# Attention inputs and encoder states split as they lie and turned by DMA transposes, in place of TensorE transposes

## The edit

The f16 parts of xn and enc_t are made where these lie, with sequence positions on the partitions, into new tiles x_s and enc_s. Each part (128 x 512 f16, 128 KB) is then written transposed into xT or encT by a DMA transpose that SyncE issues. xT and encT have two buffers each, chosen by the parity of the group, and the hardware loops take two groups per turn. The slots in which the parts are made differ from before; TensorE's transposes are gone, and the encoder states are loaded one group earlier.

```diff
-            xT = buf("xT", [P, 2, KC, GB * P], F16)
-            encT = buf("encT", [P, 2, KC, GB * P], F16)
+            x_s = buf("x_s", [P, GB, 2, H], F16)
+            enc_s = buf("enc_s", [P, GB, 2, H], F16)
+            xT = [buf(f"xT{i}", [P, 2, KC, GB * P], F16) for i in range(2)]
+            encT = [buf(f"encT{i}", [P, 2, KC, GB * P], F16) for i in range(2)]
...
-            def flips(g, n, nxt, last):
+            def splits(g, n, nxt, last):
...
                 if not crosses(g + 1):
-                    return [("x", g + 1, int(last))] if n == 2 else []
-                if opens(g + 1):
-                    return [("enc" if last else "x", g + 1, n - 2)] if n in (2, 3) else []
+                    first = 1 if isinstance(g, int) and g == 0 else 0
+                    return [("x", g + 1, n - first)] if n in (first, first + 1) and last else []
                 if last:
-                    return [("enc", g + 1, 0)] if n == 2 else []
-                return {0: [("x", g + 1, 0)], 2: [("x", g + 1, 1)], 3: [("enc", g + 1, 1)]}.get(n, [])
+                    return {0: [("enc", g + 1, 0)], 1: [("x", g + 1, 1)]}.get(n, [])
+                return {0: [("x", g + 1, 0)], 2: [("enc", g + 1, 1)]}.get(n, [])
+
+            def turns(g, n, nxt):
+
+                if not nxt:
+                    return {(gN - 1, 4): [("x", gN, 0), ("x", gN, 1)], (gN - 1, 6): [("x", gN + 1, 0)],
+                            (gN, 0): [("x", gN + 1, 1)]}.get((g, n), [])
+                return splits(g, n, nxt, False) + splits(g, n, nxt, True)
...
-                with engine.Fori(0, NG - 8) as i:
-                    g = Looped(i, 1, 2)
-                    for n in range(NS):
-                        slot(g, n, True, True, True)
+                with engine.Fori(0, (NG - 8) // 2) as i:
+                    for g in (Looped(i, 2, 2), Looped(i, 2, 3)):
+                        for n in range(NS):
+                            slot(g, n, True, True, True)
...
+                    def turn_x(g, b):
+
+                        if leads(g):
+                            sp.wait_ge(s["sc_done"], gN * GB)
+                        sp.wait_ge(s["xl_done"], at(g * GB + b + 1))
+                        sp.sem_inc(s["split_seen"], 1)
+                        for h in (HI, LO):
+                            sp.dma_start_transpose(x_cols(g, h, b), x_s[:, b, h]).then_inc(x_turned[b], 16)
+
+                    def turn_enc(g, b):
+                        sp.wait_ge(s["encl_done"], at((g - NG) * GB + b + 1))
+                        sp.sem_inc(s["split_seen"], 1)
+                        for h in (HI, LO):
+                            sp.dma_start_transpose(encT[half_of(g)][:, h, :, b * P:(b + 1) * P], enc_s[:, b, h]
+                                                   ).then_inc(enc_turned[b], 16)
...
-                        if n == 0 and cur and nxt and crosses(g + 1):
-                            load_enc(g + 1, 0)
-                            load_enc(g + 1, 1)
+                        if n == 3 and cur and nxt and crosses(g + 2) and not (isinstance(g, int) and g + 2 >= gN):
+                            load_enc(g + 2, 0)
+                            load_enc(g + 2, 1)
...
                         pass_piece(g, n)
+                        for what, k, b in turns(g, n, nxt):
+                            (turn_x if what == "x" else turn_enc)(k, b)
...
                     def keys(g, c):
                         if c == 0:
-                            pe.wait_ge(s["xTl_done"], at((g + 1) * GB))
-                            if crosses(g):
-                                pe.wait_ge(s["encTl_done"], at((g - NG + 1) * GB))
+                            for b in range(GB):
+                                pe.wait_ge(x_turned[b], at((g + 1) * 32))
+                                if crosses(g):
+                                    pe.wait_ge(enc_turned[b], at((g - NG + 1) * 32))
+                            if known(g, 1):
+                                pe.wait_ge(s["v_copied"], at((g - 1) * GB + 1))
...
-                    def flip(src, b, done):
-                        for kc in range(KC):
-                            last = nc.tensor.transpose(ps_c[:, kc], src[:, b, kc * P:(kc + 1) * P], ident[:])
-                        last.then_inc(s[done], 1)
...
-                            nc.scalar.copy(dst_t, ps_c[:]).then_inc(s[high], 1)
...
+                    def split_x(g, b):
+
+                        act.wait_ge(s["xn_done"], at(g * GB + b + 1))
+                        if known(g, 1):
+                            act.wait_ge(x_turned[b], at(g * 32))
+                        nc.scalar.copy(x_s[:, b, HI], xn[:, b]).then_inc(s["xh_done"], 1)
...
+                    def split_x(g, b):
+                        dve.wait_ge(s["xh_done"], at(g * GB + b + 1))
+                        nc.vector.tensor_tensor(x_s[:, b, LO], xn[:, b], x_s[:, b, HI], ALU.subtract
+                                                ).then_inc(s["xl_done"], 1)
...
@@ first product of the MLP, on TensorE
+                        if k == 0:
+                            for b in range(GB):
+                                pe.wait_ge(x_turned[b], 32 * (2 * NG + MB // GB))
```

More of the change, by code:

```diff
@@ L229, in xattn_layer @@
         stored = [sem(f"stored{b}") for b in range(GB)]
-        names = ("sc_done pt_done pv_done k_done q_done v_done o_done xT_done encT_done cT_done exp_done pT_copied "
-                 "k_copied q_copied v_copied xTh_done encTh_done cTh_done scaled mask_begun masked  inverted normal "
-                 "xTl_done encTl_done cTl_done stats_done aggr_done "
+        x_turned = [sem(f"x_turned{b}") for b in range(GB)]
+        enc_turned = [sem(f"enc_turned{b}") for b in range(GB)]
+        names = ("sc_done pt_done pv_done k_done q_done v_done o_done cT_done exp_done pT_copied "
+                 "k_copied q_copied v_copied xh_done ench_done cTh_done scaled mask_begun masked  inverted normal "
+                 "split_seen xl_done encl_done cTl_done stats_done aggr_done "
                  "rstd_done spread_out stats_seen xn_done centred eps_added y_done mask_ready res_ready")
@@ L297, in norms_ahead, with half_of @@
                 return not isinstance(g, int) or g + 2 <= gN + 1
-            def flips(g, n, nxt, last):
+            def splits(g, n, nxt, last):
                 if not nxt:
-                    inside = {(gN - 1, 4): (gN, 0), (gN - 1, 5): (gN, 1), (gN, 0): (gN + 1, 0), (gN, 1): (gN + 1, 1)}
+                    inside = {(gN - 1, 0): (gN, 0), (gN - 1, 1): (gN, 1), (gN - 1, 6): (gN + 1, 0), (gN, 0): (gN + 1, 1)}
                     return [("x", *inside[g, n])] if not last and (g, n) in inside else []
+                if isinstance(g, int) and g < 0:
+                    return [("x", g + 1, int(last))] if n == 2 else []
                 if not crosses(g + 1):
-                    return [("x", g + 1, int(last))] if n == 2 else []
-                if opens(g + 1):
-                    return [("enc" if last else "x", g + 1, n - 2)] if n in (2, 3) else []
+                    first = 1 if isinstance(g, int) and g == 0 else 0
+                    return [("x", g + 1, n - first)] if n in (first, first + 1) and last else []
                 if last:
-                    return [("enc", g + 1, 0)] if n == 2 else []
-                return {0: [("x", g + 1, 0)], 2: [("x", g + 1, 1)], 3: [("enc", g + 1, 1)]}.get(n, [])
+                    return {0: [("enc", g + 1, 0)], 1: [("x", g + 1, 1)]}.get(n, [])
[5 more added lines that the diff above has]
+                return splits(g, n, nxt, False) + splits(g, n, nxt, True)
             def opens(g):
                 return isinstance(g, int) and g in (0, NG)
+            def half_of(g):
+                return (g.offset if isinstance(g, Looped) else g) % 2
             def x_cols(g, h, b):
@@ L320, in x_cols @@
                     return mlp_xT[:, h, :, k * P:(k + 1) * P]
-                return xT[:, h, :, b * P:(b + 1) * P]
+                return xT[half_of(g)][:, h, :, b * P:(b + 1) * P]
             def weights(g, h):
@@ L348, in run @@
                         slot(g, n, True, True, True)
[L349 to L352, removed]
+                with engine.Fori(0, (NG - 8) // 2) as i:
+                    for g in (Looped(i, 2, NG + 2), Looped(i, 2, NG + 3)):
+                        for n in range(NS):
+                            slot(g, n, True, True, True)
                 for g in range(gN - 6, gN - 1):
@@ L430, in load_enc @@
                         if known(g, NG + 1):
-                            sp.wait_ge(s["encT_done"], at((g - NG) * GB - GB + b + 1))
+                            sp.wait_ge(s["encl_done"], at((g - NG) * GB - GB + b + 1))
                         sp.dma_start(enc_t[:, b], a["ctx"][row(g, b)]).then_inc(enc_in[b], 16)
+                    def turn_x(g, b):
[11 more added lines that the diff above has]
+                                                   ).then_inc(enc_turned[b], 16)
```

(67 more changed lines are left out.)

## The program it belongs to

```python
def reference(x, enc, mask_self, mask_cross, ...):        # x, enc: (32, 128, 512) f32
    ln = layernorm(x, ln1_s, ln1_b)
    q, k, v = split(ln @ w_qkv + b_qkv, 3)
    x = x + merge_heads(attention(heads(q), heads(k), heads(v), mask_self)) @ w_ao + b_ao
    ln = layernorm(x, ln2_s, ln2_b)
    q = ln @ w_q + b_q
    k, v = split(enc @ w_kv + b_kv, 2)
    x = x + merge_heads(attention(heads(q), heads(k), heads(v), mask_cross)) @ w_co + b_co
    ln = layernorm(x, ln3_s, ln3_b)
    return x + gelu(ln @ w1 + b1) @ w2 + b2

def attention(q, k, v, mask):
    scores = einsum('bhqd,bhkd->bhqk', q, k) / sqrt(32)
    scores = scores * mask - 10000.0 * (1.0 - mask)
    return einsum('bhqk,bhkd->bhqd', softmax(scores), v)
```

## The kernel as it stood

| | before |
|---|---|
| median of three runs | 1714.22 us (1712.44 to 1714.35) |
| profiled execution, its own time | 1713.72 us |
| its span | 1712.1 us |
| TensorE matmul (PE) | 1646.7 us busy, 96% |
| VectorE (DVE) | 1212.0 us busy, 71% |
| ScalarE (ACT) | 1089.8 us busy, 64% |
| GpSimd (POOL) | 711.3 us busy, 42% |
| DMA | 135.10 MB, mean 79 GB/s; 24.4% of 16 engines |
| granted TensorE clock, mean | 0.994 |

### One profiled run, no edit

One profiled execution on the slowest core, in us unless ns is written; L12 is line 12 of the kernel. 1 busy time (PEld: TensorE's weight loads), 2 busy tenths in 40 slices (PEclk: granted clock), 3 DMA queues, 4 the chain that ended last, 5 costly groups with the idle time before them and its releaser, 6 DMA issues. The chain is left out here.

```text
span 1712.1 us, 43085 instructions
## 1 busy us (share of the span) xinstructions
PE 1646.7 (96%) x14350; PEld 1135.2 (66%) x14350; DVE 1212.0 (71%) x3902; ACT 1089.8 (64%) x3259; POOL 711.3 (42%) x856
## 2 busy tenths in 40 slices
PE   3799999999999999999999997899999999999999
PEld 2567777677776776777767763446666666666665
DVE  6778878787776678888878774786656565666553
ACT  2578778778887888888878874563434344343433
POOL 0365656556565565565655654340202112020210
PEclk9899999999999999999999999999999999999999
DMA  5242223233232233332333313412111010101010
GB/s 163 74 128 90 83 91 95 92 87 100 84 98 69 79 103 104 101 115 97 108 114 103 97 60 115 138 49 75 44 32 56 21 56 19 64 13 63 1 50 25
DMA packets 85392, 135.10 MB, mean 79 GB/s; under 512 B 14208, under 2 KB 22400, under 8 KB 85248
## 3 DMA queue, kind: packets, MB, share of 16 engines
q1 hardware_dynamic: 85248, 133.23, 24.4%
HBM read 108.02 MB, written 25.17 MB: 78 GB/s over the span
## 5 line engine op out<-in xcount | busy, mean ns | idle before, releaser
L1271 POOL TENSOR_TENSOR a_p_s<-a_p_s,a_rcp 128x512 f32<-128x512 f32 x256 | 266.6, 1041 | 402.7 <-DVE a_rcp L899 402.4
L768 ACT ACTIVATE a_p_s<-a_t_s,a_mx 128x128 f32<-128x128 f32 x1024 | 398.8, 397 | 9.1 <-DVE a_mx L890 9.1
L1568 PE MATMUL m_ps_y<-w,m_g_r 128*128 128x512 f16 x1536 | 344.9, 379 | 2.1 <-DVE m_g_r L1703 2.1
L890 DVE CUSTOM_DVE_ANT_0 a_t_s<-a_ps_s,a_m_add 128x128 f32<-128x128 f32 x1024 | 237.0, 287 | 49.8 <-DVE a_ps_s L880 49.4
L1568 PEld LDWEIGHTS m_ps_y<-w,m_g_r 128*128 128x128 f16 x1536 | 150.0, 98 | 169.4 <-DVE m_g_r L1703 3.5
L1626 ACT ACTIVATE m_g_t<-parts,bias_cols,back 128x512 f32<-128x512 f32 x112 | 90.5, 808 | 240.3 <-DVE parts L1727 240.3
L768 ACT ACTIVATION_READ_ACCUMULATOR a_p_s<-a_t_s,a_mx 128x1 f32 x1024 | 198.1, 193 | 0.0
L759 ACT COPY a_pT<-a_ps_t 128x512 f32<-128x512 f32 x256 | 149.0, 582 | 68.5 <-PE a_ps_t L561 68.2
L1703 DVE SCALAR_TENSOR_TENSOR m_g_r<-m_g_t,up_by,m_g_r 128x512 f16<-128x512 f32 x128 | 109.4, 855 | 117.5 <-ACT m_g_r L1637 117.5
L582 PE MATMUL a_ps_q<-a_xT,w 128*128 128x256 f16 x1536 | 190.2, 274 | 0.0
L880 DVE TENSOR_TENSOR a_ps_s<-a_ps_s,a_m_mul 128x512 f32<-128x512 f32 x256 | 173.9, 679 | 19.2 <-PE a_ps_s L552 19.2
(11 more groups left out here) (151 smaller groups left out, 2953.2 us busy)
## 6 DMA issues: line engine op xcount, KB each, us to landing
w_stage<-in_w SPq DMA_DIRECT2D x64, 256.0 KB, 3.4
a_x_t<-in_x SPq DMA_DIRECT2D x32, 256.0 KB, 2.7
a_res_t<-in_x SPq DMA_DIRECT2D x32, 256.0 KB, 3.2
x_after_self<-a_y_t SPq DMA_DIRECT2D x32, 256.0 KB, 2.1
w_stage<-in_ctx SPq DMA_DIRECT2D x32, 256.0 KB, 3.2
a_x_t<-x_after_self SPq DMA_DIRECT2D x32, 256.0 KB, 2.6
a_enc_t<-in_ctx SPq DMA_DIRECT2D x32, 256.0 KB, 3.6
a_res_t<-x_after_self SPq DMA_DIRECT2D x32, 256.0 KB, 3.0
```

The source lines that it names most:

```text
L768: last = nc.scalar.activation(p_s[:, n % 2, j], t_s[:, n % 2, j], ACT.Exp, scale=-1.0, bias=mx[:, n % 2, j:j + 1], accum_out=sums[:, n % 2 ...
L890: last = nc.vector.tensor_tensor_reduce(out=t_s[:, n % 2, j], in0=ps_s[:, j, c], in1=m_add[:, b], scale=-1.0, scalar=LEAST, op0=ALU.add, o ...
L1271: nc.gpsimd.tensor_tensor(p_s[:, n % 2], p_s[:, n % 2], rcp[:, n % 2].unsqueeze(2).to_broadcast([P, HQ, P]), ALU.mult).then_inc(s["normal" ...
L1568: last = nc.tensor.matmul(ps_y[b][:], g_r[:, k % 4, hg, b * P:(b + 1) * P], w2[hw][:, j // KC, j % KC], start=(k == 0 and x == 0), stop=(k ...
```

## On the chip

The kernel now needs 1.4% more time.

The change made the kernel slower: 1735.73 us (median of four runs, 1734.16 to 1738.83) against 1713.33 us, 22.4 us more; the ratio is 1.0135 with a 95% interval of 1.0123 to 1.0148. The profiled execution took 1738.83 us, its span 1737.0 us. The first product of the MLP starts at 1052.1 us before and at 1077.2 us after, so the attention part fills some 1050 us of the span before, not the 1200 us given ahead.

What follows compares the result with a forecast made beforehand. The prediction took TensorE to bound the attention part. It summed 1714 - 65 (transposes) - 7 (idle before them) + 16 (new waits in cross groups) + 4 (start and before the MLP) = 1662 us, range 1640 to 1750 us.

Steps and rivals of the forecast that it cites:

- the hardware loops of two groups: Attention loops: the prediction's sum has no term for them.
- its high side: Slower outcome, chance 0.28: transposing DMAs far slower than plain ones, one after another; range ends at 1750 us.
- TensorE sets the time of the attention part.: Attention part: TensorE busy 349.80 of 350 us (self half), 340.77 from 700 to 1050 us; time taken off it is saved.
- The saving of 65.3 us of transposes and 6.8 us of waits: TensorE: removing transposes of xn and enc_t saves 45.2 + 20.1 us; idle time before them, 6.8 us, should go too.
- VectorE and ScalarE do the same work as before.: Making the parts: unchanged work, some 0.68 us each, now read from SBUF; ScalarE comes to about 87%, not the limit.
- One DMA transpose: a pair at about 4 us.: Transfer queue: a pair put at about 4 us, estimated from plain 256 KB transfers landing in 2.7 to 3.6 us.
- The strongest counter-case: Cross groups: eight serial transposes at 5 us take 40 us, 9.1 over the group; time near 1825 us; slower 0.28.
- 2.2 us given back by each self group: In the case of slow transposes: 16 self groups each give back 2.2 us against 146 us added by cross groups.
- 1 us of new wait in each of 16 groups, 16 us: Cross groups: last pair issued in slot 2 behind a w_stage load, about 6 us left; 16 us added.
- 4 us at the start and before the MLP: Start and before the MLP, where nothing hides a transfer: 4 us added.

## Review

### Why the prediction was wrong

It forecast 1662 us, faster by 52 us; the time was 1735.73 us, slower by 22 us. The step that failed first is a term that the prediction put at nothing without a reason, the hardware loops of two groups. The main cause of the outcome is this doubled loop body: two buffers chosen by parity made the hardware loops hold two groups, and at each of the six jumps back a group lasted 3.6 to 4.8 us longer than its neighbour, 27 us in all. With the loops written out and all else as in the change, the kernel took 1714.23 us (ratio 1.0008), 21.5 us less; with the two-group loops put into the kernel before, and nothing else, it took 1742.59 us against 1712.82. The DMA transposes themselves, as scheduled, changed almost nothing: 1714.23 us against 1716.81 for the kernel before with its loops written out. That the time lies below the 1750 us at which the prediction ended its range is luck: its high side stood for slow DMA transposes, which did not come, and not for the loop.

- *"TensorE sets the time of the attention part."* Right. It was busy for 30.18 of 30.2 us of a self group and 30.90 of 30.9 us of a cross group, and where no other wait was added, in the self loop, the short groups fell to 29.4 us.
- *The saving of 65.3 us of transposes and 6.8 us of waits.* The second failed step: the 65.3 us was too large. The busy times of rows overlap, as matmuls are pipelined: in one cross group of before, the rows of TensorE add up to 35.6 us where the engine was busy for 30.9 us. By whole groups, the transposes were 1.0 us of a self group (30.18 to 29.16) and 1.5 us of a cross group (30.90 to 29.41), so 16 x 1.0 + 16 x 1.5 = 40 us, an estimate from one group of each kind. The 6.8 us of waits all stood ahead of 61 us, at the start, and the start did become shorter.
- *"VectorE and ScalarE do the same work as before."* Near enough. The low part of the encoder states took 1122 ns from SBUF against 750 ns from PSUM, that of xn 823 ns against 685 ns, but VectorE's total rose by only 4.7 us, and its share of the span was 71% before and 70% after.
- *One DMA transpose: a pair at about 4 us.* Right in size. One lands in 2.5 us and holds SyncE for 1.25 us, where a plain transfer holds it for 0.33 us. The strongest counter-case, 5 us each in a row, did not come. It also counted 2.2 us given back by each self group, which is the saving of 72 us shared out evenly over all 32 groups; a self group, which had half the transposes of a cross group, got back 0.8 us.
- *"1 us of new wait in each of 16 groups, 16 us"*, for the last transposes of a cross group. Right for this one wait: 17.6 us, in 14 waits, for encT. It was not the only one: the short cross group idles 1.8 us, of which encT is 0.9 us, the low part of the context 0.5 us and the probabilities 0.4 us. So a cross group saved 1.5 us of work and gained 1.8 us of idle time.
- *4 us at the start and before the MLP.* Wrong in sign. The first group's context came at 75.0 us, 6.4 us earlier than before, which is about the 6.8 us of waits above; the part behind the last group took 678.0 us against 678.9.

Why better scheduling was needed to earn anything: SyncE issues in order, and eight transposes of a cross group take 10 us of its time. In the kernel with its loops written out, moving the last split of a cross group one slot earlier alone took the wait for encT from 22.8 us to 3.9 us and made the kernel 15 us slower, since the load of staged weights then went out behind the transposes, VectorE waited up to 5.24 us for it, and TensorE waited for VectorE. The load issued first with the split left where it was gave 1 us (1713.17 us). With both edits the kernel took 1702.69 us, 0.9944 of before (0.9928 to 0.9961). Of the 40 us that the transposes cost on TensorE, that form gives back some 10 us against the kernel before, and some 14 us against it with its loops written out. Which waits hold the rest was read from lists only (6.9 us for probabilities, 6.5 us for the context, 3.8 us for encT from 600 to 1000 us) and not tried.

What stays open in part: why a loop of two groups stalls and one of one group does not. VectorE stands still at a jump for up to 6.2 us with no wait shown. From 150 to 360 us, inside the self loop, the loop of one group ran without one packet of the instruction queues, and the loops of two groups took 19 packets each, with TensorE's transposes and with DMA transposes alike. This reads as if the short body was at hand at each jump and the long one was brought in again on every turn. The kernels with their loops written out took 31 and 33 packets in that time and had no such stall. That the engines stand still until the code at the jump's target is there fits all of this, but it is argued: no run varied the length of the loop in any other way.

### What to carry to other kernels

A second buffer chosen by parity is not free if it makes a hardware loop's body longer: look in the trace for one long group per turn, and price the jump apart from the buffers. Price what is taken off a pipelined engine by the busy time of a whole period (here a group), with and without it, not by the sum of a row. Work moved to DMA has a second price in the queue that issues it: list what stands behind it in that queue, and who waits for that.

### What the runs showed of the hardware

- A jump back in a loop of two groups cost 2.9 us in a self group and 6.6 to 7.7 us in a cross group of the kernel with TensorE's transposes, and 3.6 to 4.8 us in the changed one. The Trainium skill, "Runtime: NRT & Kernel Launch", section "Instruction fetch mechanics", says that a taken branch whose target is outside the two pages that an engine holds forces a DMA fetch before execution goes on. The trace agrees as far as it shows this: three instruction packets within the stretch around one jump, and VectorE idle for 6.2 us there; and a loop of one group ran from 150 to 360 us without an instruction packet and without a long group.
- An idle time of about 4 us on TensorE was followed by a granted clock near 1.2 GHz: 0.60 and 0.55 of 2.4 GHz in the two stretches of 4 us behind the stall at 681 to 685 us, in which TensorE had been busy for 1.09 of 4 us. That group lost 4.4 us of idle time and 3.3 us by slower matmuls. Not every jump did this: in the changed kernel's group from 227.9 to 260.9 us, which was 3.6 us longer than its neighbour, the mean granted clock was 1.00.
- DMA transposes of 128 KB from SBUF to SBUF took more engine time than plain transfers. The queue's share rose from 24.4% of 1712.1 us to 31.9% of 1737.0 us, that is by 136 us of all 16 engines for 200 transposes, 0.68 us each or 192 GB/s; the plain transfers of before make 133.23 MB in 418 us, 319 GB/s. Their packets of 2 KB took 392 us before and 389 us after, so the rise is that of the transposes. The Trainium skill, "Advanced Engine Details and Errata", section "X-Bar Transpose (TRN2)", calls transposing DMAs as fast as regular ones and expects 350 to 400 GB/s per NeuronCore; here the measurement decides, 0.6 of the plain rate.
